# The cross-attention context of an eight-core kernel: transposed by TensorE instead of loaded transposed

## The chip, the cores and the metric

One Trainium2 chip runs the program on 8 cores at once, cores 0 to 3 on one die and 4 to 7 on the other. Every core has its own copy of all inputs in device memory; four cores share one batch row's context and each of them makes 32 of the row's 128 output tokens. Nothing is exchanged between cores. The metric is device time in microseconds (us) of the slowest core. Engines are TensorE (PE in the rows; PEld is its weight load), VectorE (DVE), ScalarE (ACT), GpSimd (POOL) and SyncE (SP), which here only issues transfers.

## What is computed

Three blocks with residuals run one after the other: cross-attention of 128 tokens over 2048 context rows of 128 values, a state-space block, and a mixture of experts. The change touches the inputs of the first:

```python
def _L0_xattn_ref(text_hidden, vision_tokens, vision_mask, Wq, Wk, Wv, Wo):
    q = (text_hidden @ Wq).reshape(B, T_text, 16, 128).transpose(0, 2, 1, 3)
    k = (vision_tokens @ Wk).reshape(B, T_vis, 8, 128).transpose(0, 2, 1, 3)
    v = (vision_tokens @ Wv).reshape(B, T_vis, 8, 128).transpose(0, 2, 1, 3)
    k, v = jnp.repeat(k, 2, axis=1), jnp.repeat(v, 2, axis=1)
    scores = jnp.einsum('bhtd,bhsd->bhts', q, k) / sqrt(128)
    scores = jnp.where(mask, scores, -jnp.inf)
    out = jnp.einsum('bhts,bhsd->bhtd', softmax(scores), v)
    return out.transpose(0, 2, 1, 3).reshape(B, T_text, 2048) @ Wo

x = x + _L0_xattn_ref(_layernorm(x), ctx_1024, mask, Wq, Wk, Wv, Wo)
x = x + _L0_attn_ref(_layernorm(x), ...)      # state-space block
x = x + _L0_ffn_ref(_layernorm(x), ...)       # 16 experts, 2 chosen, one shared
```

## The kernel before

Each core computes attention in 16 units `n` (one query head each); two units that share a key head form a pair `i`. Keys and values are never formed: the key weight is folded into the query (`fold_weights` and `project_q(0)` for pair 0, `project_q` and `fold_k` for later pairs), so scores are query times context directly, and the weighted sums of context are projected afterwards. Products in full precision are split: an operand becomes a rounded high part (`..._hi`, type fp32r) and a remainder (`..._lo`), and three products are summed.

So the context is needed in two layouts. `ctxT_hi`/`ctxT_lo` (128 features on the partitions, 2048 rows along each) is the moving operand of the scores in `bank_scores`, four banks `j` of 512 rows. `ctx_hi`/`ctx_lo` (rows on the partitions, 16 chunks of 128) is the stationary operand of the weighted sums in `context_high` and `context_low`. Before, both layouts come from device memory: the host passes the transposed copy `ctx_t` too. SP loads `ctxT_raw` in four transfers of 256 KB (line 269: 2 KB of one feature's row per partition), and later `ctx_raw` in one of 1 MB (line 272: sixteen pieces of 512 B per partition).

The program is written by hand, one instruction stream for each engine, with semaphores between them; each engine runs its stream strictly in the written order. The start, up to the first unit's scores, runs like this:

- SP issues, in this order: `x`, the four parts of `ctxT_raw`, the mask (broadcast to all partitions), the weights of pair 1 (`wqk[1]`), `ctx_raw`, the first output weights (`wvo[0]`), and, once pair 0's query is on PE's output, the rest. ACT issues `wqk[0]` itself.
- PE: 14 dummy transposes of an identity matrix that keep its clock up (`keep_clock`, WARM_START), `fold_weights(0)`, 4 dummies (WARM_FOLD), the transposes of the normalised `xn` (line 604), `fold_weights(1)`, `project_q(0)`, 4 dummies (WARM_Q), then the units.
- ACT: copy of folded weights (line 828), copy of `xnT` (line 830), `high_ctxT(0)` and `(1)` (line 821), `high_qk(0)`, `high_ctxT(2)` and `(3)`, half of the additive mask `pen` (line 839), then the exponentials of unit 0 (line 781).
- DVE: layer norm of `x`, the copy of the second folded half (line 1032), `ctxT_lo` of banks 0 and 1 (line 987), `qk_lo`, `ctxT_lo` of banks 2 and 3, the other half of `pen` (line 1040), then unit 0: `mask_bank` for four banks (line 996: scale, add the mask, keep the maximum), `unit_max` (line 1001), and the copy of pair 1's query `qT` out of PSUM (line 1061) before unit 1's banks. For all later pairs this copy is ACT's `take_q`.
- POOL: constants, the reciprocal root for the layer norm, then, once `ctx_raw` is there, `ctx_hi` and `ctx_lo` in two halves (lines 341 and 343).

PE's order after unit 0's four banks is `project_q(1)`, banks 0 and 1 of unit 1, `fold_k(1)` (needs `qT`), banks 2 and 3, and then the first `turn_probs` (line 442), which transposes unit 0's probabilities and needs its exponentials. From there the units repeat:

```python
bank_scores(n, 0); bank_scores(n, 1)
fold_k(1)
bank_scores(n, 2); bank_scores(n, 3)
turn_probs(0, 0); turn_probs(0, 1)
```

Of the kernel before, what the change touches and what calls it, by code (L numbers as in the profile page):

```python
# [16 lines left out]
P = 128  # L17
# [10 lines left out]
S = 2048  # L28
ST = S // P
BANK = 512  # L30
NB = S // BANK
# [25 lines left out]
HT_GROUP = (0, 1, 2, 2, 3, 3)  # L57
EPS = 1e-5

WARM_START, WARM_FOLD, WARM_Q, WARM_OUT, WARM_SSM, WARM_TURN, WARM_STEPS, WARM_SILU, WARM_Y, WARM_MOE = 14, 4, 4, 6, 22, 5, 2, 16, 2, 13  # L60


def cross_attention_ssm_moe(nc, x, live_row, ctx, ctx_t, mask, wqk, wvo, wv_t, win_t, small_by_row, small_by_head, wout_t, w1, w2, out):
    with ExitStack() as stack:
        def sem(name):
            return stack.enter_context(nc.semaphore(name))
# [4 lines left out]
        def sbuf_in(scope):  # L71
            return lambda name, shape, dt=F32: scope.enter_context(nc.sbuf_tensor(name, shape, dt))
# [34 lines left out]
        a_sb = sbuf_in(attn)  # L107
        pt = [a_sb("pt0", [P, ST, BANK], F32R)]
        with ExitStack() as staging:
            ctxT_raw = sbuf_in(staging)("ctxT_raw", [P, S])  # L110
            ctx_raw = sbuf_in(staging)("ctx_raw", [P, ST, P])
            mask_u8 = sbuf_in(staging)("mask_u8", [P, S], U8)
            xn = sbuf_in(staging)("xn", [P, D])
# [93 lines left out]


        x_in, mask_in, vec_in = sem("x_in"), sem("mask_in"), sem("vec_in")
        ctxT_in = [sem(f"ctxT_in{j}") for j in range(NB)]  # L210
        ctx_in, wvo_in = sem("ctx_in"), sem("wvo_in")
        wqk_in = [sem(f"wqk_in{buf}") for buf in range(2)]
        win_in, wout_in, w1_in, w2_in, out_sent = sem("win_in"), sem("wout_in"), sem("w1_in"), sem("w2_in"), sem("out_sent")

# [38 lines left out]
        def y_bank(s, h):  # L253
            return (sc_ps[:, 3 - 2 * h] if s == LAST else misc_ps[:, h * D:(h + 1) * D])[:, 0:D]

        def hT_bank(c):
            return (tr_ps[:, 0], tr_ps[:, 1], misc_ps, pv_ps)[HT_GROUP[c]]

# [5 lines left out]
        @block.sync  # L264
        def _(sp):
            sp.dma_start(x_sb[:], x).then_inc(x_in, 16)
            for j in range(NB):
                cols = slice(j * BANK, (j + 1) * BANK)
                sp.dma_start(ctxT_raw[:, cols], ctx_t[:, cols]).then_inc(ctxT_in[j], 16)
            sp.dma_start(mask_u8[:], mask.partition_broadcast(P)).then_inc(mask_in, 16)  # L270
            sp.dma_start(wqk_sb[:, 1], wqk[1]).then_inc(wqk_in[1], 16)
            sp.dma_start(ctx_raw[:], ctx.rearrange("(n p) v -> p n v", p=P)).then_inc(ctx_in, 16)
            sp.dma_start(wvo_sb[:], wvo[0]).then_inc(wvo_in, 16)
            sp.wait_ge(qk_ps, 1)
            sp.dma_start(wqk_sb[:, 0], wqk[2]).then_inc(wqk_in[0], 16)
            sp.dma_start(wv_last[:], wv_t).then_inc(wv_in, 16)
            sp.dma_start(by_row[:], small_by_row).then_inc(vec_in, 16)
            sp.dma_start(by_head[:].rearrange("p k h -> p (k h)"), small_by_head.partition_broadcast(P)).then_inc(vec_in, 16)
            sp.dma_start(live_cols[:], live_row.partition_broadcast(P)).then_inc(vec_in, 16)
            sp.dma_start(wout[:], wout_t.rearrange("(j p) n -> p j n", p=P)).then_inc(wout_in, 16)  # L280
            sp.dma_start(win[:], win_t.rearrange("(k p) n -> p k n", p=P)).then_inc(win_in, 16)
            sp.dma_start(w1_sb[:], w1.rearrange("(k p) g h -> p k g h", p=P)).then_inc(w1_in, 16)

            for i in range(1, NKV):
                if 2 <= i < LAST:
                    sp.wait_ge(qk_ps, i)
                    sp.dma_start(wqk_sb[:, (i + 1) % 2], wqk[i + 1]).then_inc(wqk_in[(i + 1) % 2], 16)
                sp.wait_ge(wvo_split, i)
                sp.dma_start(wvo_sb[:], wvo[i]).then_inc(wvo_in, 16)

            sp.wait_ge(pv, LAST)
            sp.dma_start(w2_sb[:], w2).then_inc(w2_in, 16)
            sp.wait_ge(res_ok, 1)
            sp.dma_start(out.rearrange("t (q c) -> q t c", q=PARTS), res[:]).then_inc(out_sent, 16)
            sp.wait_ge(out_sent, 16)

        @block.gpsimd
        def _(pool):
# [36 lines left out]
                    pool.tensor_tensor(yacc[:], yacc[:], y_new[:, h], ALU.add).then_inc(y_ok, 1)  # L335

            pool.memset(yacc[:], 0.0).then_inc(y_ok, 1)
            pool.wait_ge(ctx_in, 16)
            for half in range(2):
                ts = slice(half * ST // 2, (half + 1) * ST // 2)  # L340
                pool.tensor_tensor(ctx_hi[:, ts], ctx_raw[:, ts], zero[:].unsqueeze(2).broadcast_to([P, ST // 2, P]), ALU.add).then_inc(ctx_high, 1)
                pool.wait_ge(ctx_high, half + 1)
                pool.tensor_tensor(ctx_lo[:, ts], ctx_raw[:, ts], ctx_hi[:, ts].bitcast(F32), ALU.subtract).then_inc(ctx_low, 1)
# [45 lines left out]
        def _(pe):  # L389
# [5 lines left out]
            def fold_weights(h):  # L395

                pe.wait_ge(wqk_in[0], 16)
                for k in range(KT):
                    last = nc.tensor.matmul(sc_ps[:, h, k * P:(k + 1) * P], wqk_sb[:, 0, k * 2 * P + h * P:k * 2 * P + (h + 1) * P],
                                            wqk_sb[:, 0, KT * 2 * P:], start=True, stop=True)  # L400
                last.then_inc(fold_ps, 1)

            def project_q(p):

# [193 lines left out]
            pe.wait_ge(const_ok, 1)  # L598
            keep_clock(tr_ps[:, 1], WARM_START)
            fold_weights(0)  # L600
            keep_clock(tr_ps[:, 1], WARM_FOLD)
            pe.wait_ge(xn_ok, 1)
            for k in range(KT):
                last = nc.tensor.transpose(tr_ps[:, 0, k * P:(k + 1) * P], xn[:, k * P:(k + 1) * P], ident[:])
            last.then_inc(xnT_ps, 1)
            fold_weights(1)
            pe.wait_ge(xnT_ok, 1)
            project_q(0)
            keep_clock(tr_ps[:, 1], WARM_Q)
            for n in range(NU):  # L610
                if n % 2 == 0:
                    even_slot(n)
# [158 lines left out]
        def _(act):  # L771
# [44 lines left out]
                nc.scalar.copy(qk_hi[:, p % 2], misc_ps[:, 0:2 * P]).then_inc(qkhi_ok, 1)  # L816

            def high_ctxT(j):
                act.wait_ge(ctxT_in[j], 16)
                js = slice(j * BANK, (j + 1) * BANK)  # L820
                nc.scalar.copy(ctxT_hi[:, js], ctxT_raw[:, js]).then_inc(ctxT_high, 1)


            act.dma_start(wqk_sb[:, 0], wqk[0]).then_inc(wqk_in[0], 16)
# [1 line left out]

            act.wait_ge(fold_ps, 1)
            nc.scalar.copy(folded(0), sc_ps[:, 0, 0:KT * P].rearrange("p (k d) -> p k d", k=KT)).then_inc(fold_ok[0], 1)
            act.wait_ge(xnT_ps, 1)
            nc.scalar.copy(xnT[:], tr_ps[:, 0, 0:KT * P].rearrange("p (k t) -> p k t", k=KT)).then_inc(xnT_ok, 1)  # L830
            for j in range(2):
                high_ctxT(j)
            high_qk(0)
            for j in range(2, NB):
                high_ctxT(j)
# [5 lines left out]
            for n in range(NU):  # L841
# [10 lines left out]
                elif n == 3:  # L852
                    high_probs(2, 0)
                    high_probs(2, 1)
                    high_qk(2)
                    exponentials(n)
                    high_probs(2, 2)
                    high_probs(2, 3)
                elif u == 0:
                    if i >= 2:  # L860
                        high_outT(i - 2)
                    if n > 0:
                        high_probs(n - 1, 0)
                        high_probs(n - 1, 1)
                        high_probs(n - 1, 2)
                    if i >= 2:
                        high_v(i - 2)
                    if n > 0:
                        high_probs(n - 1, 3)
                    exponentials(n)  # L870
                    if 1 <= i < LAST:
                        take_q(i + 1)
                elif i == 0:
                    high_qk(1)
                    high_probs(0, 0)
                    high_probs(0, 1)
                    exponentials(n)
                else:
                    high_probs(n - 1, 0)
                    high_probs(n - 1, 1)  # L880
                    if i < LAST:
                        high_qk(i + 1)
                    high_probs(n - 1, 2)
                    high_probs(n - 1, 3)
                    exponentials(n)
                    if i == LAST:
                        high_outT(LAST - 1)
                    if i >= 2:
                        divide_y(i - 2)
# [84 lines left out]
        def _(dve):  # L974
# [52 lines left out]
            dve.wait_ge(x_in, 16)  # L1027
            normalise(xn, x_sb, 1, slice(0, P))


            dve.wait_ge(fold_ps, 2)
            nc.vector.tensor_copy(folded(1), sc_ps[:, 1, 0:KT * P].rearrange("p (k d) -> p k d", k=KT)).then_inc(fold_ok[1], 1)

            for j in range(NB):
                js = slice(j * BANK, (j + 1) * BANK)
                low_copy(ctxT_lo[:, js], ctxT_raw[:, js], ctxT_hi[:, js], ctxT_high, j + 1, ctxT_low)
                if j == 1:
                    low_qk(0)
            dve.wait_ge(mask_in, 16)
            nc.vector.tensor_scalar(pen[:, 0:S // 2], mask_u8[:, 0:S // 2], -1.0, -MASKED, ALU.add, ALU.mult).then_inc(pen_ok[0], 1)  # L1040
            for n in range(NU):
# [6 lines left out]
                if n == 3:  # L1048
# [6 lines left out]
                    low_probs(2, 2)  # L1055
                    low_probs(2, 3)
                    continue
                if n == 1:

                    dve.wait_ge(q_ps, 1)  # L1060
                    nc.vector.tensor_copy(qT[:], misc_ps[:, 0:2 * P]).then_inc(q_ok, 1)
                for j in range(NB):
                    if n == 1 and j == NB - 1:
                        low_qk(1)
# [240 lines left out]
```

## Time and profile before

| | |
|---|---|
| time, median of 3 runs | 184.4 us (184.23 to 184.45) |
| the profiled execution: its time | 184.75 us |
| its span on the slowest core, core 6 | 183.0 us |
| spans of cores 0 to 7 | 181.2, 179.6, 181.0, 180.3, 178.7, 182.0, 183.0, 179.9 us |
| PE busy on core 6 | 171.9 us (94%) |
| DVE, ACT, POOL busy on core 6 | 118.0, 102.0, 52.0 us |
| device memory read by core 6 | 16.02 MB |

The time of an execution is that of its slowest core, and it includes 1.75 us outside that core's span (184.75 less 183.0). PE is busy nearly everywhere; how far a core falls behind another is decided before PE becomes continuously busy, so the start is where the eight cores have to be read one by one.

### The profile page before, as it was taken

Reading aid. Unit: us, or ns where it says so; the run is one execution under the profiler, and the core shown is the slowest. Engines: PE = TensorE matmul, PEld = TensorE weight load, DVE = VectorE, ACT = ScalarE, POOL = GpSimd, SP = SyncE. Lnnn points to the kernel's source line nnn. Section 1 sums busy time; section 2 is a strip of 40 time slices with the busy share of each in tenths; the row PEclk is TensorE's granted clock in tenths of the full one; section 3 lists DMA queues with packets and bytes.
Section 4 is the critical chain, followed back from the end, with each engine's and each line's share of the span. In section 5 each row is a group of like instructions: output and inputs, shape, how many; then the busy total and the mean of one; then the engine's idle time right before and its main releaser. Section 6 shows DMA issues by size and latency. Waiting matters only on the chain.

```text
span 183.0 us, 3158 instructions; the slowest of 8 cores (178.7 to 183.0 us)
## 1 busy us (share of the span) xinstructions
PE 171.9 (94%) x1171; PEld 147.8 (81%) x1171; DVE 118.0 (64%) x386; ACT 102.0 (56%) x179; POOL 52.0 (28%) x68
## 2 busy tenths in 40 slices
PE   5939999999999999999999999999999999998872
PEld 5928888878888888898889888888889898985540
DVE  1348897669396848757694878496776545853541
ACT  2253668374658556584756485657648530764540
POOL 2100999225003700640082019004601331042000
PEclk9996999999999999999999999999999999999999
DMA  4998489941200030021004000200110980000000
GB/s 127 179 257 264 83 303 360 333 196 51 96 0 2 11 136 0 2 89 58 0 0 147 0 0 2 72 0 4 25 48 16 333 338 5 4 0 0 4 0 7
DMA packets 5635, 16.25 MB, mean 89 GB/s; under 512 B 756, under 2 KB 1780, under 8 KB 5236
## 3 DMA queue, kind: packets, MB, share of 16 engines
q1 hardware_dynamic: 5476, 15.72, 27.5%
q10 hardware_dynamic: 144, 0.33, 0.5%
q8 instruction: 9, 0.15, 0.3%
q14 instruction: 6, 0.05, 0.1%
HBM read 16.02 MB, written 0.03 MB: 88 GB/s over the span
## 4 chain that ended last, share of the span: by engine, by line
PE 85%; DMA 5%; DVE 4%; issue 2%; ACT 1%; POOL 1%; SPq 0%; POOLq 0%; DVEq 0%
PE tr_ps L442 15%; PE pv_ps L455 14%; PE sc_ps L432 8%; PE sc_ps L428 8%; PE sc_ps L429 8%; PE pv_ps L461 7%; DMA ctxT_raw<-in_ctx_t 5%; PE misc_ps L410 4%; PE sc_ps L455 2%; PE misc_ps L417 2%; PE sc_ps L657 2%; PE sc_ps L762 2%; PE misc_ps L391 1%; PE misc_ps L392 1%; PE misc_ps L393 1%
## 5 line engine op out<-in xcount | busy, mean ns | idle before, releaser
L776 ACT CAST pt<-tr_ps 128x512 fp32r<-128x512 f32 x64 | 36.7, 588 | 45.9 <-PE tr_ps L442 45.8
L1007 DVE TENSOR_TENSOR pt<-tr_ps,pt 128x512 fp32r<-128x512 f32 x64 | 43.3, 687 | 16.8 <-ACT pt L776 16.7
L996 DVE CUSTOM_DVE_ANT_0 probs<-sc_ps,pen 128x512 f32<-128x512 f32 x64 | 43.2, 686 | 16.6 <-issue 16.4
L455 PE MATMUL pv_ps<-pt,ctx_hi 128*128 128x512 f32 x112 | 44.0, 418 | 0.0
L442 PE MATMUL tr_ps<-ident,probs 128*128 128x128 f32 x256 | 37.4, 273 | 0.1
L442 PEld LDWEIGHTS tr_ps<-ident,probs 128*128 128x128 f32 x256 | 30.6, 140 | 6.1 <-issue 1.0
L781 ACT ACTIVATE probs<-probs,nmax 128x2048 f32<-128x2048 f32 x16 | 32.2, 2010 | 3.7 <-DVE nmax L1001 3.2
L428 PE MATMUL sc_ps<-ctxT_hi,qk_hi 128*128 128x512 f32 x64 | 29.0, 452 | 2.7 <-ACT qk_hi L816 2.7
L461 PE MATMUL pv_ps<-pt,ctx_lo 128*128 128x256 f32 x112 | 31.4, 280 | 0.0
L328 POOL TENSOR_TENSOR outT_lo<-outT,outT_hi 128x256 fp32r<-128x256 f32 x7 | 5.1, 729 | 78.7 <-ACT outT_hi L789 78.7
L432 PE MATMUL sc_ps<-ctxT_hi,qk_lo 128*128 128x512 f32 x64 | 25.8, 404 | 0.1
L429 PE MATMUL sc_ps<-ctxT_lo,qk_hi 128*128 128x512 f32 x64 | 25.6, 400 | 0.0
L455 PEld LDWEIGHTS pv_ps<-pt,ctx_hi 128*128 128x128 f32 x112 | 21.1, 188 | 3.9 <-issue 0.3
L461 PEld LDWEIGHTS pv_ps<-pt,ctx_lo 128*128 128x128 f32 x112 | 21.2, 190 | 0.5
L428 PEld LDWEIGHTS sc_ps<-ctxT_hi,qk_hi 128*128 128x128 f32 x64 | 12.2, 191 | 4.3 <-ACT qk_hi L816 2.9
L432 PEld LDWEIGHTS sc_ps<-ctxT_hi,qk_lo 128*128 128x128 f32 x64 | 12.3, 192 | 3.3 <-DVE qk_lo L987 0.5
L429 PEld LDWEIGHTS sc_ps<-ctxT_lo,qk_hi 128*128 128x128 f32 x64 | 12.4, 194 | 1.0
L335 POOL TENSOR_TENSOR yacc<-yacc,y_new 128x256 f32<-128x256 f32 x14 | 10.3, 739 | 6.0 <-ACT y_new L805 5.5
L324 POOL TENSOR_TENSOR wvo_lo<-wvo_sb,wvo_hi 128x640 fp32r<-128x640 f32 x7 | 11.0, 1567 | 0.6
L498 PE MATMUL tr_ps<-ident 128*128 128x128 f32 x52 | 8.7, 325 | 1.9 <-POOL ident L307 1.9
L498 PEld LDWEIGHTS tr_ps<-ident 128*128 128x128 f32 x52 | 7.6, 171 | 2.0 <-POOL ident L307 1.9
L410 PEld LDWEIGHTS misc_ps<-xnT,wqk_sb 128*128 128x128 f32 x64 | 8.6, 202 | 0.7 <-ACT xnT L830 0.2
(210 smaller groups left out, 228.1 us busy)
## 6 DMA issues: line engine op xcount, KB each, us to landing
w_sb<-in_w SPq DMA_DIRECT2D x1, 3072.0 KB, 12.8
w_sb<-in_w SPq DMA_DIRECT2D x1, 2992.0 KB, 21.5
wvo_sb<-in_wvo SPq DMA_DIRECT2D x8, 320.0 KB, 3.0
wqk_sb<-in_wqk SPq DMA_DIRECT2D x7, 320.0 KB, 4.4
win<-in_win_t SPq DMA_DIRECT2D x1, 1288.0 KB, 13.7
ctxT_raw<-in_ctx_t SPq DMA_DIRECT2D x4, 256.0 KB, 9.5
wout<-in_wout_t SPq DMA_DIRECT2D x1, 512.0 KB, 10.8
wqk_sb<-in_wqk ACTq DMA_DIRECT2D x1, 320.0 KB, 3.1
```

The costliest lines, as they stand in the source:

```text
L410: last = nc.tensor.matmul(misc_ps[:, h * P:(h + 1) * P], wqk_sb[:, p % 2, k * 2 * P + h * P:k * 2 * P + (h + 1) * P], xnT[:, k], start=(k ...
L428: nc.tensor.matmul(sc_ps[:, j], qk_hi[:, buf, cols], ctxT_hi[:, js], start=True, stop=False)
L429: nc.tensor.matmul(sc_ps[:, j], qk_hi[:, buf, cols], ctxT_lo[:, js], start=False, stop=False)
L432: nc.tensor.matmul(sc_ps[:, j], qk_lo[:, buf, cols], ctxT_hi[:, js], start=False, stop=True).then_inc(scores, 1)
L442: last = nc.tensor.transpose(tr_ps[:, g % 2, s * P:(s + 1) * P], probs[:, m % 2, t * P:(t + 1) * P], ident[:])
L455: nc.tensor.matmul(pv_bank(s).rearrange("p (z h t) -> p z h t", z=2, h=2)[:, :, heads], ctx_hi[:, t], pt[s % 2][:, t].rearrange("p (z h t) ...
L461: last = nc.tensor.matmul(pv_bank(s)[:, 0:2 * P], ctx_lo[:, t], pt[s % 2][:, t, 0:2 * P], start=False, stop=(t == ST - 1))
L498: nc.tensor.transpose(bank[:, 0:P], ident[:], ident[:])
L776: nc.scalar.copy(pt[(m // 2) % 2][:, 4 * g:4 * g + 4, c:c + P], tr_ps[:, g % 2].rearrange("p (s t) -> p s t", s=4)).then_inc(turned_hi, 1)
L781: nc.scalar.activation(probs[:, n % 2], probs[:, n % 2], ACT.Exp, bias=nmax[:, n % 2:n % 2 + 1], scale=1.0, accum_out=zsum[:, n:n + 1]).th ...
L996: nc.vector.tensor_tensor_reduce(probs[:, n % 2, js], sc_ps[:, j], pen[:, js], SCALE, -3e38, ALU.add, ALU.max, mx[:, n % 2, j:j + 1]).then ...
L1007: nc.vector.tensor_tensor(buf[:, t4, 2 * P + c:3 * P + c], tr_ps[:, g % 2].rearrange("p (s t) -> p s t", s=4), buf[:, t4, c:c + P].bitcast ...
```

## The change

The transposed copy is no longer loaded. `ctx_raw` comes first, in four transfers of 256 KB in the places of `ctxT_raw` (each partition now gets four pieces of 512 B in each), with a semaphore for each, and the transfer of 1 MB later in the queue is gone. PE transposes each part into a PSUM bank (`turn_context(j)`, four transposes of 128x128); the 8 dummy transposes of WARM_FOLD and WARM_Q go. ACT's `high_ctxT` and DVE's `low_ctxT` read the PSUM bank instead of SBUF. POOL can begin `ctx_hi` when the first two parts are there. The copy of pair 1's query moves from DVE to ACT, ahead of unit 0's exponentials.

```diff
+        def turned_ctx(j):
+            return (sc_ps[:, 2], sc_ps[:, 3], tr_ps[:, 1], tr_ps[:, 0])[j]
 ...
             for j in range(NB):
-                sp.dma_start(ctxT_raw[:, cols], ctx_t[:, cols]).then_inc(ctxT_in[j], 16)
+                sp.dma_start(ctx_raw[:, 4 * j:4 * j + 4], ctx[j * BANK:(j + 1) * BANK].rearrange("(n p) v -> p n v", p=P)).then_inc(ctx_in[j], 16)
             sp.dma_start(mask_u8[:], mask.partition_broadcast(P)).then_inc(mask_in, 16)
             sp.dma_start(wqk_sb[:, 1], wqk[1]).then_inc(wqk_in[1], 16)
-            sp.dma_start(ctx_raw[:], ctx.rearrange("(n p) v -> p n v", p=P)).then_inc(ctx_in, 16)
 ...
-            pool.wait_ge(ctx_in, 16)
             for half in range(2):
+                for j in (2 * half, 2 * half + 1):
+                    pool.wait_ge(ctx_in[j], 16)
 ...
+            def turn_context(j):
+                pe.wait_ge(ctx_in[j], 16)
+                for s in range(4):
+                    last = nc.tensor.transpose(turned_ctx(j)[:, s * P:(s + 1) * P], ctx_raw[:, 4 * j + s], ident[:])
+                last.then_inc(ctx_turned, 1)
 ...
             def high_ctxT(j):
-                act.wait_ge(ctxT_in[j], 16)
+                act.wait_ge(ctx_turned, j + 1)
                 js = slice(j * BANK, (j + 1) * BANK)
-                nc.scalar.copy(ctxT_hi[:, js], ctxT_raw[:, js]).then_inc(ctxT_high, 1)
+                nc.scalar.copy(ctxT_hi[:, js], turned_ctx(j)).then_inc(ctxT_high, 1)
 ...
+                    if n == 0:
+                        take_q(1)
                     exponentials(n)
 ...
-                if n == 1:
-                    dve.wait_ge(q_ps, 1)
-                    nc.vector.tensor_copy(qT[:], misc_ps[:, 0:2 * P]).then_inc(q_ok, 1)
```

PE at the start of the program, before:

```order
L498 MATMUL tr_ps<-ident 128x128 x14
L399 MATMUL sc_ps<-wqk_sb 128x128 x2
L498 MATMUL tr_ps<-ident 128x128 x4
L604 MATMUL tr_ps<-ident,xn 128x128 x2
L399 MATMUL sc_ps<-wqk_sb 128x128 x2
L410 MATMUL misc_ps<-xnT,wqk_sb 128x128 x4
L498 MATMUL tr_ps<-ident 128x128 x4
L428 MATMUL sc_ps<-ctxT_hi,qk_hi 128x512
```

The same place now:

```order
L506 MATMUL tr_ps<-ident 128x128 x14
L400 MATMUL sc_ps<-wqk_sb 128x128 x2
L408 MATMUL sc_ps<-ident,ctx_raw 128x128 x4
L612 MATMUL tr_ps<-ident,xn 128x128 x2
L400 MATMUL sc_ps<-wqk_sb 128x128 x2
L408 MATMUL sc_ps<-ident,ctx_raw 128x128 x4
L418 MATMUL misc_ps<-xnT,wqk_sb 128x128 x4
L408 MATMUL tr_ps<-ident,ctx_raw 128x128 x8
L436 MATMUL sc_ps<-ctxT_hi,qk_hi 128x512
```

The four turns (L408) stand where the dummies (L498) stood and before and after `project_q(0)` (L410, now L418); PE waits in order, so `project_q(0)` now stands behind the arrival of part 1 and the first scores behind that of part 3.

ACT from the folded weights to unit 0's exponentials, before:

```order
L828 COPY wqk_sb<-sc_ps 128x2x128
L830 COPY xnT<-tr_ps 128x256
L821 CAST ctxT_hi<-ctxT_raw 128x512 x2
L816 CAST qk_hi<-misc_ps 128x256
L821 CAST ctxT_hi<-ctxT_raw 128x512 x2
L839 ACTIVATE pen<-mask_u,masked_bias 128x1024
L781 ACTIVATE probs,zsum<-probs,nmax 128x2048
```

The same place now:

```order
L838 COPY wqk_sb<-sc_ps 128x2x128
L831 CAST ctxT_hi<-sc_ps 128x512
L841 COPY xnT<-tr_ps 128x256
L831 CAST ctxT_hi<-sc_ps 128x512
L826 CAST qk_hi<-misc_ps 128x256
L831 CAST ctxT_hi<-tr_ps 128x512 x2
L849 ACTIVATE pen<-mask_u,masked_bias 128x1024
L822 COPY qT<-misc_ps 128x256
L791 ACTIVATE probs,zsum<-probs,nmax 128x2048
```

The first cast (L821, now L831) stands ahead of the copy of `xnT`, and the query copy (L822) stands ahead of the exponentials (L791).

## Rows read from the trace of the kernel before

**Rows 1.** Cores: span of a core, and its mean granted TensorE clock.

```profile
core 4: 178.7 us, clock 1.000
core 6: 183.0 us, clock 0.991
```

**Rows 2.** Chain that ended last, core 6, first 40 us: start, us, what.

```profile
1.69 9.37 DMA ctxT_raw<-in_ctx_t
...
13.54 0.24 PE sc_ps L429
...
14.46 0.43 PE sc_ps L429
...
21.06 0.87 PE tr_ps L442 x8
```

**Rows 3.** The same chain on core 4, first 30 us.

```profile
0.79 3.89 DMA x_sb<-in_x
...
7.13 0.45 PE sc_ps L399 x4
7.59 1.21 PE misc_ps L410 x8
...
10.97 0.69 DVE pen L1040
...
16.93 0.87 PE tr_ps L442 x8
```

**Rows 4.** Stretches, core 7: us, five engines' busy us, clock, DMA share, GB/s.

```profile
0.00:3.00 3.00, 1.11 (x5) 1.11 (x6) 0.00 (x0) 1.28 (x1) 1.16 (x13) 1.00 0.18 39
3.00:5.00 2.00, 2.00 (x11) 1.74 (x9) 0.00 (x0) 0.00 (x0) 0.00 (x0) 1.00 0.96 308
5.00:7.00 2.00, 1.84 (x9) 1.53 (x8) 1.17 (x4) 0.37 (x1) 0.82 (x2) 1.00 0.88 147
...
11.00:13.00 2.00, 2.00 (x9) 1.65 (x10) 1.96 (x5) 1.06 (x2) 0.00 (x0) 1.00 1.01 314
```

**Rows 5.** Timeline, core 6: start, us, issuing queue, what.

```profile
4.64 1.47 SPq L272 DMA_DIRECT2D ctx_raw<-in_ctx  x1
```

**Rows 6.** Costliest groups of the page: xcount, then busy us, mean ns, idle before.

```profile
L776 ACT CAST pt<-tr_ps 128x512 fp32r<-128x512 f32 x64 | 36.7, 588 | 45.9 <-PE tr_ps L442 45.8
L1007 DVE TENSOR_TENSOR pt<-tr_ps,pt 128x512 fp32r<-128x512 f32 x64 | 43.3, 687 | 16.8 <-ACT pt L776 16.7
L996 DVE CUSTOM_DVE_ANT_0 probs<-sc_ps,pen 128x512 f32<-128x512 f32 x64 | 43.2, 686 | 16.6 <-issue 16.4
```

**Rows 7.** Timeline of DVE, core 7: start, us, line, idle before and its releaser.

```profile
5.08 0.43 DVE L977 BATCH_NORM_STATS2 stats<-x_sb 128x6 f32<-128x256 f32 x1 [5.08 <-DMA x_sb<-in_x]
```

**Rows 8.** Timeline of DVE, core 0, around unit 0's masking.

```profile
13.35 0.69 DVE L1040 TENSOR_SCALAR pen<-mask_u 128x1024 bf16<-128x1024 uint8 x1 [0.16 <-DMA mask_u<-in_mask]
14.09 0.69 DVE L996 CUSTOM_DVE_ANT_0 probs<-sc_ps,pen 128x512 f32<-128x512 f32 x1
...
16.67 0.16 DVE L1001 TENSOR_REDUCE nmax<-mx 128x1 f32<-128x4 f32 x1
16.75 0.42 DVE L1061 COPY qT<-misc_ps 128x256 f32<-128x256 f32 x1
```

**Rows 9.** Timeline of ACT, core 0: unit 0's exponentials.

```profile
16.86 2.01 ACT L781 ACTIVATE probs<-probs,nmax 128x2048 f32<-128x2048 f32 x1 [2.37 <-DVE nmax L1001]
18.78 0.18 ACT L781 ACTIVATION_READ_ACCUMULATOR probs<-probs,nmax 128x1 f32 x1
```

**Rows 10.** Chain that ended last, core 0.

```profile
19.31 0.87 PE tr_ps L442 x8
```

**Rows 11.** Timeline of POOL, core 6: the split of the context.

```profile
18.58 1.89 POOL L341 TENSOR_TENSOR ctx_hi<-ctx_raw,zero 128x1024 fp32r<-128x1024 f32 x1 [13.08 <-DMA ctx_raw<-in_ctx]
20.55 2.40 POOL L343 TENSOR_TENSOR ctx_lo<-ctx_raw,ctx_hi 128x1024 fp32r<-128x1024 f32 x1
22.89 1.90 POOL L341 TENSOR_TENSOR ctx_hi<-ctx_raw,zero 128x1024 fp32r<-128x1024 f32 x1
```

More of the change, by code:

```diff
@@ L58 @@
 EPS = 1e-5
-WARM_START, WARM_FOLD, WARM_Q, WARM_OUT, WARM_SSM, WARM_TURN, WARM_STEPS, WARM_SILU, WARM_Y, WARM_MOE = 14, 4, 4, 6, 22, 5, 2, 16, 2, 13
+WARM_START, WARM_OUT, WARM_SSM, WARM_TURN, WARM_STEPS, WARM_SILU, WARM_Y, WARM_MOE = 14, 6, 22, 5, 2, 16, 2, 13
 def cross_attention_ssm_moe(nc, x, live_row, ctx, ctx_t, mask, wqk, wvo, wv_t, win_t, small_by_row, small_by_head, wout_t, w1, w2, out):
@@ L109, in cross_attention_ssm_moe @@
         with ExitStack() as staging:
-            ctxT_raw = sbuf_in(staging)("ctxT_raw", [P, S])
             ctx_raw = sbuf_in(staging)("ctx_raw", [P, ST, P])
@@ L209, in cross_attention_ssm_moe @@
         x_in, mask_in, vec_in = sem("x_in"), sem("mask_in"), sem("vec_in")
-        ctxT_in = [sem(f"ctxT_in{j}") for j in range(NB)]
-        ctx_in, wvo_in = sem("ctx_in"), sem("wvo_in")
+        ctx_in = [sem(f"ctx_in{j}") for j in range(NB)]
+        wvo_in, ctx_turned = sem("wvo_in"), sem("ctx_turned")
         wqk_in = [sem(f"wqk_in{buf}") for buf in range(2)]
@@ L267, in _ @@
             for j in range(NB):
-                cols = slice(j * BANK, (j + 1) * BANK)
-                sp.dma_start(ctxT_raw[:, cols], ctx_t[:, cols]).then_inc(ctxT_in[j], 16)
+                sp.dma_start(ctx_raw[:, 4 * j:4 * j + 4], ctx[j * BANK:(j + 1) * BANK].rearrange("(n p) v -> p n v", p=P)).then_inc(ctx_in[j], 16)
             sp.dma_start(mask_u8[:], mask.partition_broadcast(P)).then_inc(mask_in, 16)
             sp.dma_start(wqk_sb[:, 1], wqk[1]).then_inc(wqk_in[1], 16)
-            sp.dma_start(ctx_raw[:], ctx.rearrange("(n p) v -> p n v", p=P)).then_inc(ctx_in, 16)
             sp.dma_start(wvo_sb[:], wvo[0]).then_inc(wvo_in, 16)
@@ L600, in _ @@
             fold_weights(0)
-            keep_clock(tr_ps[:, 1], WARM_FOLD)
+            turn_context(0)
             pe.wait_ge(xn_ok, 1)
@@ L606, in _ @@
             fold_weights(1)
+            turn_context(1)
             pe.wait_ge(xnT_ok, 1)
             project_q(0)
-            keep_clock(tr_ps[:, 1], WARM_Q)
+            turn_context(2)
+            turn_context(3)
             for n in range(NU):
@@ L828, in _ @@
             nc.scalar.copy(folded(0), sc_ps[:, 0, 0:KT * P].rearrange("p (k d) -> p k d", k=KT)).then_inc(fold_ok[0], 1)
+            high_ctxT(0)
             act.wait_ge(xnT_ps, 1)
             nc.scalar.copy(xnT[:], tr_ps[:, 0, 0:KT * P].rearrange("p (k t) -> p k t", k=KT)).then_inc(xnT_ok, 1)
-            for j in range(2):
-                high_ctxT(j)
+            high_ctxT(1)
             high_qk(0)
@@ L1028, in _, with low_ctxT @@
             normalise(xn, x_sb, 1, slice(0, P))
+            def low_ctxT(j):
+                js = slice(j * BANK, (j + 1) * BANK)
+                low_copy(ctxT_lo[:, js], turned_ctx(j), ctxT_hi[:, js], ctxT_high, j + 1, ctxT_low)
+            low_ctxT(0)
             dve.wait_ge(fold_ps, 2)
             nc.vector.tensor_copy(folded(1), sc_ps[:, 1, 0:KT * P].rearrange("p (k d) -> p k d", k=KT)).then_inc(fold_ok[1], 1)
[L1034 to L1038, printed above, removed]
+            low_ctxT(1)
+            low_qk(0)
+            low_ctxT(2)
+            low_ctxT(3)
             dve.wait_ge(mask_in, 16)
```

## The prediction

> **What bounds the kernel now.** I read the cores first, then the chain of waits of several cores, then the stretches and timelines of the start.
>
> The spans differ by over 4 us: 178.7 on core 4, 183.0 on core 6 [rows 1]. The chain shows where. On core 6 PE's first turn of probabilities (line 442) starts at 21.06, on core 4 at 16.93 [rows 2, 3]. Span less that start is 161.9 and 161.8. From the first turn on PE works without a break and every core needs the same time; so the span is the start of the first turn plus 161.85, and only the start of the program is to be predicted, on the core that is last in it.
>
> Core 6 waits there for the transposed context: part 1, issued at about 1.7, is there at 11.06 [rows 2]. Nothing before that is short of an engine. Then PE's clock falls: scores matmuls take 0.43 instead of 0.24 us (six such steps in the chain, 14.04 to 16.59) [rows 2], which is the lower of its two levels and the 0.991 of the mean clock. Core 4 is the picture of a core that doesn't wait for context: its chain runs from the landing of x (0.79 + 3.89 = 4.68) over `fold_weights(1)` and `project_q(0)` to the mask half `pen` at 10.97 and the first turn at 16.93 [rows 3]. On core 0 the mask's transfer, behind the context in the queue, is what `pen` waits for (13.35) [rows 8].
>
> **The change part by part.**
>
> *Transfers.* The first megabyte in SP's queue stays a megabyte; only its pieces change, from 2 KB strips 8 KB apart to 512 B rows that together are one unbroken block. The trace has both kinds. On core 7 the engines move 147 GB/s between 5 and 7 us, when strips are in flight, at a busy share of 0.88, and 314 GB/s between 11 and 13, largely the later `ctx_raw` in 512 B pieces, at 1.01 [rows 4]. That gives 3.4 us for the megabyte at the higher rate and 7.1 at the lower. I take the higher, as it belongs to the same bytes in the same pieces. By 5.0 us core 7 has moved 3 x 39 + 2 x 308 = 733 KB, of which x and `wqk[0]` are 459; the remaining 775 KB need 2.5 us, so the last byte of part 3 moves at 7.5 and that of part 1 at 5.8. A part counts as landed when the last DMA engine is through with it: x and `wqk[0]` had been moved by 4.1 at these rates, yet x landed at 5.08 [rows 4, 7], a lag of 1.0. I add 1.2 as an estimate (core 6's part 1 lagged far more): part 1 at 7.0, part 3 at 8.7, and the mask within about 1.5 us behind it. SP's issue of all 16 chunks took 1.47 us [rows 5], so a quarter costs about 0.4, as does a strip transfer; nothing waits for SP.
>
> The Trainium skill ("DMA: Bandwidth & Descriptors", section "Why small descriptors are slow") speaks against this: each packet carries a fixed overhead of about 3 cycles, so small descriptors load slower; by its figures I estimate 19/16 against 67/64, some 13% more time than the strips took, and core 6's part 1 would come after 11.06. Here the 512 B rows moved at twice the strips' rate, so the trace does not agree; it would make the third rival below likelier.
>
> *The path from x.* With context early, every core follows core 4's chain, and the last is the one with the latest x: core 7, 5.08 [rows 7]. On core 4 `pen` starts 10.97 - 4.70 = 6.27 after x. Now `turn_context(1)` stands between `fold_weights(1)` and `project_q(0)`: four transposes, half of a row of eight at 0.87, so 0.44. `turn_context(0)` lies in PE's wait for `xn`, where four dummies stood; it costs nothing unless part 0 is later than about 6.6, then it delays all behind it. After `project_q(0)` (x + 2.90 + 0.44 + 1.21 = x + 4.55) come turn 2 (0.44), ACT's cast of bank 2 from PSUM (0.59), DVE's two subtractions of banks 2 and 3 (about 0.65 each, start to start) [rows 6], and handovers of some 0.07: `pen` is ready at x + 6.95, on core 7 at 12.03. So these turns cost 0.7 us against core 4's chain, while turn 3 lies beside ACT and DVE. Casts and subtractions from PSUM take 588 and 687 ns [rows 6], no more than from SBUF.
>
> *POOL beside `pen`.* The split of the context now starts at part 1's landing, 7.0 instead of 18.58, and POOL's four operations run back to back: the second starts 1.97 after the first, the third at 4.31 and ends at 6.21 [rows 11]. So at 12.03 POOL is in its third (11.31 to 13.21). What `pen` costs beside it no row shows. From one side: DVE's bank masks run at 686 ns all through, POOL busy or not [rows 6], so nothing. From the other: `pen` turns 1024 elements in the 0.69 us that the bank mask needs for 512 [rows 8], SBUF to SBUF, so it uses more of the paths into SBUF than any DVE row that ran beside POOL, and might wait for the running operation, up to 2.40 us. Since `pen` is of the second kind, I take the wait to the end of the running operation: 1.18.
>
> The skill ("SBUF — State Buffer", section "Who interferes with whom") states this as a rule: VectorE in a two-port mode and GpSimd lock a shared pair of ports, and whoever comes second blocks for the whole instruction. No row of this trace shows it; by it the sum has the 1.18, without it the first rival holds.
>
> *The query copy.* On DVE it stood between `unit_max` and unit 1 (16.75, 0.42), and PE's `fold_k` waited for it. On ACT it lies in idle time ahead of the exponentials, whose maximum comes later; it can hold them only if `wqk[1]` lands over 2 us late. On core 0 the first turn came 19.31 - 14.09 = 5.22 after the first bank mask [rows 8, 10]. Now unit 0's exponentials are last: 18.78 + 0.18 is 4.87 after it [rows 8, 9], with the handover 4.95. DVE is nearly full in the next microseconds and may give some back: I take 5.0, a gain of 0.2, with bounds 4.95 and 5.22.
>
> *Sum, core 7:* `pen` at 13.21, first bank mask 0.74 later (13.35 to 14.09 on core 0) 13.95, first turn 18.95, span 180.8. That is 2.2 below core 6's 183.0, so 182.55 against this execution's 184.75. The runs' median lies 0.35 lower, at 184.4: forecast 182.2 us.
>
> **The rivals.**
>
> *No wait beside POOL.* For: no DVE row waited for POOL's work. Against: `pen`'s double pace. 1.18 less: 181.0.
>
> *`pen` waits behind all of POOL's split.* If POOL's queued operations each get in ahead, `pen` starts after the fourth, 2 x 4.31 = 8.62 after part 1. The last core is then that with the latest part 1, about 8.0: `pen` at 16.6, first turn 22.4, span 184.2, time 185.6. Slower. It decides from about 15.7 on, that is with part 1 at 7.1 or later. Against: POOL itself waits for its own result between operations, which lets DVE in.
>
> *The context comes no earlier.* The slow stretch may belong to eight cores starting at once and not to the strips. Then core 6 has part 1 at 11.06 again, and now PE's turn (0.44), `project_q(0)` (1.21), turn 2 (0.44), cast and subtractions (1.9) all follow it: `pen` at 15.1, first turn 20.8, 184.05; with up to 0.4 behind POOL and the lower clock, as now, 6 x 0.19 = 1.1 more. Middle 184.6. For: the rate fell from 308 to 147 GB/s just when all cores had begun on their context [rows 4], and no row has 512 B pieces at 5 us.
>
> *The clock.* With the dummies gone PE idles for part 0 and part 1, and the clock may come up later or fall as on core 6: 1.1 on the forecast, 183.3. Against: later, between 8 and 13 us, PE now has more work.
>
> **How the numbers follow.** Forecast 0.45 (181.7 to 182.9), no wait 0.19, behind all of POOL 0.11, context no earlier 0.17, clock 0.08. The range 180.8 to 184.9 takes in the first two, the clock and most of the third; the upper half of "no earlier" and the second rival are left out. Faster than 184.03 (0.2%, about what a measurement of this kernel can tell from no change): 0.45 + 0.19 + 0.08 + 0.03 of "no earlier" = 0.75; same 0.06 of it plus 0.01 = 0.07; slower 0.08 of it and 0.10 = 0.18.
>
> **What would show it.** In the changed profile: POOL's `ctx_hi` starting near 7 on all cores (context early) or near 11 on some; the first turn near 19, with 161.85 behind it; spans of the cores closer together, as x decides and not the context; `pen` starting at the end of a POOL operation, or right behind the fourth subtraction; first bank mask to first turn 5.0. I am wrong if part 1 still lands after 9 us on some core, or if the stretch behind the first turn is no longer 161.85, because POOL's or DVE's earlier work disturbs it.

## The result, and the profile after

The changed kernel is slower. Its median is 187.4 us (187.0 to 187.6, four runs) against 184.3 for the kernel before on the same chip: a ratio of 1.020 (95% interval 1.017 to 1.024; the two medians alone give 1.017). The prediction, 182.2 with a range of 180.8 to 184.9, has the wrong sign. Here and below medians take in all executions, while ratios are those on record for executions in the fast state (of e3's ten, for instance, three at 187.2 to 187.6 are left out), so the two differ somewhat.

The cores, as in [rows 1]:

```profile
core 2: 184.4 us, clock 0.991
...
core 4: 181.2 us, clock 0.996
core 5: 184.0 us, clock 0.991
core 6: 185.9 us, clock 0.987
```

The other four lie at 181.4 to 181.9. The forecast had the spans closer together, with the arrival of `x` setting them; instead three cores (2, 5 and 6) stand out, at a lower mean clock.

The chain that ended last on core 6, as in [rows 2], and on core 4, as in [rows 3] (start, us, what):

```profile
2.80 11.03 DMA ctx_raw<-in_ctx
...
13.88 1.12 PE tr_ps L408 x4
14.99 0.43 PE sc_ps L436
...
18.91 0.04 DVE probs L1008
...
21.69 2.10 ACT probs L791 x2
23.80 0.04 issue
23.84 1.09 PE tr_ps L450 x8
```

```profile
2.80 8.32 DMA ctx_raw<-in_ctx
11.12 0.04 issue
11.16 0.67 PE tr_ps L408 x4
...
13.08 1.06 DVE pen L1054
14.14 0.04 issue
14.19 0.04 DVE probs L1008
...
19.11 1.09 PE tr_ps L450 x8
```

On every core the chain now begins with the last context part. It lands at 11.64, 11.61, 13.40, 11.01, 11.12, 13.11, 13.83 and 11.46 us (cores 0 to 7); the forecast was 8.7. Span less first turn is 185.9 - 23.84 = 162.1 on core 6 and 181.2 - 19.11 = 162.1 on core 4, so all of the loss lies ahead of the first turn.

What the transfers do meanwhile, in stretches of core 0 (as in [rows 4]: five engines' busy us, clock, DMA share, GB/s):

```profile
5.00:7.00 2.00, 1.82 (x11) 1.50 (x11) 0.88 (x4) 0.39 (x2) 0.82 (x2) 1.00 1.11 298
7.00:9.00 2.00, 1.97 (x16) 1.66 (x15) 1.17 (x3) 1.43 (x3) 1.36 (x1) 1.00 0.88 90
9.00:11.00 2.00, 0.83 (x8) 0.59 (x6) 1.49 (x3) 0.96 (x2) 1.92 (x2) 1.00 0.82 104
```

Up to 7 us the context moves at 298 GB/s (248 to 308 on the eight cores), close to the 314 forecast, in the pieces of 512 B that were thought to be the question. Then, with the engines still busy (0.88, 0.82), the rate falls to 90 and 104. Cores 2, 5 and 6, the three latest, fall too (100 to 125 between 7 and 9 us); cores 1, 3, 4 and 7 keep 218 to 247. By 7 us most of the context is over; the next transfer in the queue is the mask, 128 reads of the same 2 KB.

DVE and POOL on core 6 around `pen` (DVE's half of it, here and below), as in [rows 8, 11] (start, us, engine, line):

```profile
16.25 2.62 DVE L1054 TENSOR_SCALAR pen<-mask_u 128x1024 bf16<-128x1024 uint8 x1
18.91 0.69 DVE L1008 CUSTOM_DVE_ANT_0 probs<-sc_ps,pen 128x512 f32<-128x512 f32 x1
```

```profile
8.33 1.89 POOL L342 TENSOR_TENSOR ctx_hi<-ctx_raw,zero 128x1024 fp32r<-128x1024 f32 x1 [2.76 <-DMA ctx_raw<-in_ctx]
...
15.94 2.39 POOL L344 TENSOR_TENSOR ctx_lo<-ctx_raw,ctx_hi 128x1024 fp32r<-128x1024 f32 x1
18.28 0.75 POOL L346 TENSOR_SCALAR_AFFINE_SELECT after<-after 128x128 f32<-128x128 f32 x1
```

The same two on core 2, where `pen` comes first:

```profile
15.36 0.68 DVE L1054 TENSOR_SCALAR pen<-mask_u 128x1024 bf16<-128x1024 uint8 x1
```

```profile
15.50 2.77 POOL L344 TENSOR_TENSOR ctx_lo<-ctx_raw,ctx_hi 128x1024 fp32r<-128x1024 f32 x1
```

On core 6 `pen` takes 2.62 us instead of 0.69 and ends 0.54 after POOL's `ctx_lo` (15.94 + 2.39 = 18.33). On cores 1, 3, 4 and 7 it takes 0.93 to 1.56 and ends 0.55 or 0.56 after POOL's third operation; on cores 0, 2 and 5 it takes 0.68 or 0.69.

So on core 6 the 5.08 us from the landing of part 3 (13.83) to the first bank mask (18.91) have three parts: 2.69 that core 2 needs as well (13.40 to 16.09), 0.46 for a slow turn 3 (1.12 instead of 0.66 us, the granted clock falling to 0.50 between 14 and 17 us), and 1.93 for `pen`.

### The profile page after: what moved, and what is told of

It reads as the page before. It is cut to its first block, busy times and chain, and to the rows that moved or that the text cites. A ratio compares the mean times of both kernels' runs of the same rounds, so it can differ in the third digit from the quotient of the medians.

```text
span 185.9 us, 3175 instructions; the slowest of 8 cores (181.2 to 185.9 us)
## 1 busy us (share of the span) xinstructions
PE 173.8 (94%) x1179; PEld 149.6 (80%) x1179; DVE 119.5 (64%) x385; ACT 102.4 (55%) x180; POOL 52.5 (28%) x68
## 4 chain that ended last, share of the span: by engine, by line
PE 82%; DMA 6%; DVE 4%; issue 3%; ACT 1%; SPq 1%; POOL 1%; POOLq 0%; DVEq 0%
PE tr_ps L450 15%; PE pv_ps L463 14%; PE sc_ps L436 8%; PE sc_ps L437 8%; PE sc_ps L440 8%; PE pv_ps L469 7%; DMA ctx_raw<-in_ctx 6%; PE misc_ps L418 3%; PE sc_ps L463 2%; PE sc_ps L667 1%; PE sc_ps L772 1%; PE misc_ps L425 1%; PE misc_ps L394 1%; PE misc_ps L393 1%; PE misc_ps L392 1%
## 5 line engine op out<-in xcount | busy, mean ns | idle before, releaser
L791 ACT ACTIVATE probs<-probs,nmax 128x2048 f32<-128x2048 f32 x16 | 32.1, 2009 | 2.1 <-DVE nmax L1013 1.6
L322 POOL TENSOR_TENSOR wvo_hi<-wvo_sb,zero 128x640 fp32r<-128x640 f32 x7 | 8.8, 1256 | 0.0
L506 PE MATMUL tr_ps<-ident 128*128 128x128 f32 x44 | 7.0, 321 | 1.9 <-POOL ident L307 1.9
L418 PE MATMUL misc_ps<-xnT,wqk_sb 128*128 128x128 f32 x64 | 8.7, 281 | 0.0
```

The costliest lines, as they stand in the source:

```text
L418: last = nc.tensor.matmul(misc_ps[:, h * P:(h + 1) * P], wqk_sb[:, p % 2, k * 2 * P + h * P:k * 2 * P + (h + 1) * P], xnT[:, k], start=(k ...
L791: nc.scalar.activation(probs[:, n % 2], probs[:, n % 2], ACT.Exp, bias=nmax[:, n % 2:n % 2 + 1], scale=1.0, accum_out=zsum[:, n:n + 1]).th ...
```

## The experiments

The theories: M, the mask's 128 reads of one row hold up the end of the context; S, later F, the context's small pieces lose against what is in flight beside them; V, eight cores that load a megabyte at once are slow at its end, whatever stands behind it; L, `pen` waits for POOL's running operation; C, part of the loss is PE's clock. Ratios are against the kernel before on the same chip, with 95% intervals; the changed kernel's is 1.020.

**e1: a mask row for each partition.**

```diff
-            sp.dma_start(mask_u8[:], mask.partition_broadcast(P)).then_inc(mask_in, 16)
+            sp.dma_start(mask_u8[:], mask).then_inc(mask_in, 16)
...
-        mask=mask[b],
+        mask=np.tile(mask[b], (P, 1)),
```

> The changed kernel, but the mask is passed 128 times over and each partition reads a row of its own: the same 256 KB in the same place of the queue, and no longer 128 reads of one 2 KB row. Theory M (the 128 reads of one row, which all cores now make while the context's last part is in flight, hold that part back): mask packets go from a median of about 300 ns on the disturbed cores to about 84 ns, part 3 lands near 9 on all cores instead of 11.0 to 13.8, the first turn of probabilities starts at 19 to 20, time 182.5 to 184. Theory S (pieces of 512 B leave some DMA engines behind) and theory V (eight cores that load a megabyte at once are slow at the end, whatever stands behind it): part 3 still at 11 to 14 on some cores, 186.5 to 188.

185.6 us, 1.011 (1.008 to 1.014): about half of the loss is gone. Stretches of core 0, then the last context part on the latest core, core 2:

```profile
7.00:9.00 2.00, 2.00 (x16) 1.78 (x14) 0.96 (x2) 1.33 (x3) 1.61 (x1) 1.00 0.88 274
9.00:11.00 2.00, 1.19 (x9) 0.91 (x8) 1.26 (x4) 1.07 (x3) 1.92 (x2) 1.00 0.71 183
```

```profile
2.80 9.41 DMA ctx_raw<-in_ctx
```

The same bytes in the same place of the queue now move at 274 instead of 90 GB/s at the same busy share (158 to 314 on the eight cores). The trace's records of the mask's packets (2 KB each) say the same: between 7 and 9 us their median took 229 to 594 ns on cores 0, 2, 5 and 6 of the changed kernel and 84 to 95 ns on the others; in e1 it is 84 ns on all. But part 3 lands at 10.6 to 12.2 on the six cores that wait for it, not near 9: M is a part of the answer, by the time about half.

**e2: the mask issued when part 3 has landed**, behind the weights of pair 1.

```diff
+            sp.dma_start(wqk_sb[:, 1], wqk[1]).then_inc(wqk_in[1], 16)
+            sp.wait_ge(ctx_in[NB - 1], 16)
             sp.dma_start(mask_u8[:], mask.partition_broadcast(P)).then_inc(mask_in, 16)
-            sp.dma_start(wqk_sb[:, 1], wqk[1]).then_inc(wqk_in[1], 16)
```

> The changed kernel, but SP issues the mask only once part 3 of the context has landed, behind the weights of pair 1. Theory M: part 3 lands near 9 on all cores, the mask near 11.5, still ahead of the fourth subtraction; first turn 19 to 20 except where the mask's landing decides, time 182.5 to 184.5. Theories S and V: part 3 lands at 11 to 14 on some cores as in the changed kernel, the mask 2 us behind it, time 187 to 189.

187.75 us, 1.020 (1.016 to 1.025), so by its time alone it speaks for the rivals S and V. Its chain on core 0 says otherwise:

```profile
2.80 6.87 DMA ctx_raw<-in_ctx
...
9.69 6.30 DMA mask_u<-in_mask
```

With no mask in flight part 3 lands at 9.3 to 10.3 on all cores. The time doesn't fall because the mask itself takes 4.1 to 6.4 us, not the 2 expected, and now ends the wait; on seven cores PE, idle until then, also needs 5.39 to 6.79 from the first bank mask to the first turn instead of 4.92.

**e9: as e2, with a mask row for each partition** (the two edits together).

> As e2 (the mask is issued once part 3 has landed), with a mask row of its own for each partition. In e2 the mask landed 4.1 to 6.4 us after its issue, with the context out of the way. Theory M (many reads of one row are slow by themselves): now 2 to 2.5 us after its issue, near 12 on all cores, pen starts at 12 to 12.5, time 183.5 to 185. Rival (the mask is slow because the next weights are in flight beside it): still 4 to 6 us, time 187 to 188.

183.75 us, 1.000 (0.997 to 1.003). The same chain on core 0:

```profile
2.80 6.63 DMA ctx_raw<-in_ctx
...
9.45 2.78 DMA mask_u<-in_mask
```

The mask lands 2.7 to 3.2 us after its issue where the chains show it. From e2 to e9 only the rows that are read differ, so the many reads of one row are what is slow, and not the weights in flight beside them. With e1, M is shown.

**e3: context in pieces of 2 KB.** Each partition reads four consecutive rows; the rows' order within a part changes in both layouts alike (the mask, all ones here, would have to be reordered with them).

```diff
-ctx[j * BANK:(j + 1) * BANK].rearrange("(n p) v -> p n v", p=P)
+ctx[j * BANK:(j + 1) * BANK].rearrange("(p n) v -> p n v", p=P)
```

> The changed kernel, but each partition reads four consecutive context rows of a part, one piece of 2 KB instead of four of 512 B (the rows stand in another order within a part, the same in both layouts). Theory S: part 3 lands near 9 on all cores, 182.5 to 184. Theories M and V: part 3 at 11 to 14 on some cores, time 186.5 to 188.

184.2 us, 1.002 (0.999 to 1.006). PE waits for part 3 on core 4 alone, and there it lands at 10.29:

```profile
2.65 7.64 DMA ctx_raw<-in_ctx
```

The context is in time although the mask is still read from one row. So the larger pieces alone bring back nearly all of the loss. V is not borne out: in e2 and e3 eight cores still load the megabyte at once.

**e5: as e1, the mask rows cut into pieces of 512 B too.**

```diff
+            sp.dma_start(mask_u8[:].rearrange("p (n v) -> p n v", n=NB), mask.rearrange("n p v -> p n v")).then_inc(mask_in, 16)
...
+        mask=np.tile(mask[b].reshape(NB, 1, BANK), (1, P, 1)),
```

> The changed kernel with a mask row of its own for each partition, as in e1, and that row cut into four pieces of 512 B, the size of the context's pieces. In e1 part 3 still landed at 10.6 to 12.3 on six cores, with mask packets of 2 KB behind it in the queue; in e2, with no mask in flight, at 9.3 to 10.3. Theory F (an engine that still has small pieces to read gets less than its share beside engines that already read large ones): with small mask pieces part 3 lands near 10, time 184 to 185. Rival (the mask's bytes hold the context back whatever their pieces): part 3 as in e1, 10.6 to 12.3, time 185.6; if small pieces are slow as such, later still.

183.9 us, 1.000 (0.996 to 1.005). Part 3 on core 6, the latest of the cores that wait for it:

```profile
2.80 8.31 DMA ctx_raw<-in_ctx
```

Making the mask's pieces smaller brings the context earlier: on the six cores that wait for it, it comes at 9.8 to 11.1 instead of 10.6 to 12.2. This is what theory F says, each time from one trace; that the ratio falls from 1.011 to 1.000 is clear of the intervals.

**e6: e3 and e1 together.**

> Context in pieces of 2 KB (e3) and a mask row of its own for each partition (e1). Theory: two separate causes, reads of one row and pieces smaller than what is in flight beside them. With 2 KB pieces part 3 was in time already (waited for on one core, 10.3), so the mask's rows change little: 183.5 to 184.3. Rival (the mask's single row still sets the last core through the context or the mask itself): 182 to 183.

184.3 us, 1.002 (0.998 to 1.005), as e3: with 2 KB context pieces the mask's rows bring nothing that this can tell.

**e4: POOL's split after `pen`.**

```diff
+            pool.wait_ge(pen_ok[0], 1)
             for half in range(2):
```

> The changed kernel, but POOL begins the split of the context only when DVE's half of pen is made. Theory L (pen, which takes 0.69 us alone, lasts until POOL's running operation ends): pen takes 0.69 on every core, up to 1.9 less than on core 6 of the changed kernel; part 3 lands as late as there, so the time falls by 0.5 to 1.9, to 185.5 to 187. Rival (pen is slow for another reason, the late context say): pen still takes 0.9 to 2.6 on five cores, time 187.4.

186.7 us, 1.015 (1.007 to 1.023), within the expected 185.5 to 187. On all cores `pen` takes 0.68, as on core 6:

```profile
13.07 0.68 DVE L1055 TENSOR_SCALAR pen<-mask_u 128x1024 bf16<-128x1024 uint8 x1
```

So POOL's operation is what lengthened it. The fall in time itself is within its uncertainty.

**e7: e3 and e4 together.**

> Context in pieces of 2 KB (e3), and POOL's split of the context only once DVE's half of pen is made (e4). Theory L (pen waits for POOL's running operation): pen takes 0.69 on all cores instead of 0.68 to 2.18, the slowest cores gain 0.4 to 1.2 and the time is 183.0 to 183.8. Rival (pen's wait is hidden on the last core): 184.2.

183.3 us, 1.000 (0.996 to 1.004). `pen` takes 0.68 or 0.69 everywhere; the intervals of e3 and e7 overlap, so a gain is not shown, only the wait gone.

**e10: dummies in the wait for part 3.**

```diff
             turn_context(2)
+            keep_clock(pv_ps, 24)
             turn_context(3)
```

> The changed kernel with 24 dummy transposes (about 2.6 us) between turn 2 and turn 3, so that PE doesn't idle while part 3 is late. Theory C (part of the loss is PE's clock, which falls on the cores that wait over 2 us for part 3: scores at 0.43 instead of 0.23, first bank mask to first turn 6.28 instead of 4.93): the clock stays up, 4.9 to 5.0 from first mask to first turn on all cores, the time falls by 0.7 to 1.4 to 186.0 to 186.7. Rival (the clock is a side effect, the landing alone sets the end; or the dummies hold up turn 3 as long as they save): 187.0 to 188.

186.2 us, 1.011 (1.006 to 1.016). In the changed kernel, core 2 has its first bank mask at 16.09 and its first turn at 22.37, 6.28 later, straight behind scores; core 4 needs 4.92. With the dummies every core needs 4.93, the slowest, core 1, among them: 17.76 and 22.69. PE's row of the first turn, first on core 2 of the changed kernel, then on core 1 of e10, where it now waits for the exponentials alone:

```profile
22.37 1.03 PE L450 MATMUL tr_ps<-ident,probs 128*128 128x128 f32 x8
```

```profile
22.69 1.09 PE L450 MATMUL tr_ps<-ident,probs 128*128 128x128 f32 x8 [0.69 <-ACT probs L792]
```

So the clock costs 1.35 us from mask to turn on cores 2 and 5 of the changed kernel, where a late part 3 leaves PE idle. What that is in time is only roughly known: the intervals lie just apart (up to 1.016, from 1.017), and the medians give 1.014 against 1.017. The dummies themselves delay turn 3 to 12.35 or later, on core 1 to 13.94.

**e8: the kernel before with the query copy on ACT.**

> The kernel before with one part of the change: pair 1's query is copied by ACT ahead of unit 0's exponentials, not by DVE. Prediction's term: from the first bank mask to the first turn 5.0 instead of 5.22, so 0.2 less, a ratio of 0.999. Rival (ACT's copy delays the exponentials): no gain or up to 0.4 more.

183.8 us, 0.997 (0.993 to 1.002): not told from no change. In the timeline of core 0 the first turn follows the first bank mask by 4.94 instead of 5.06 (14.09 to 19.15; the chain of [rows 10] lists the same turns from 19.31 on), but the eight turns, now waiting for the exponentials, take 1.09 instead of 1.03: 6.03 to their end against 6.09.

**e11: e7 with 19 instead of 14 dummies at the start.** In e3's trace PE on core 3 idles for its weights and then runs slowly for five microseconds:

```profile
6.04 1.22 PE L400 MATMUL sc_ps<-wqk_sb 128*128 128x128 f32 x4 [0.91 <-DMA wqk_sb<-in_wqk]
7.06 1.10 PE L408 MATMUL sc_ps<-ident,ctx_raw 128*128 128x128 f32 x4
...
9.23 1.06 PE L408 MATMUL sc_ps<-ident,ctx_raw 128*128 128x128 f32 x4
```

> e7 (context in 2 KB pieces, POOL's split after pen) with 19 instead of 14 dummies at the start. On cores whose weights land late PE idled for up to 0.9 us and then ran the turns at 1.06 instead of 0.60, some 1.5 us in all up to the first scores. Theory (that slow spell sets the last core in some executions): 0.3 to 1.0 less than e7, 182.3 to 183.0, a ratio of 0.992 to 0.997. Rival (the arrival of x sets the last core, or the dummies delay the weights' fold as much as they save): as e7, 183.3.

183.2 us, 0.995 (0.991 to 0.998). Faster than before, but its interval overlaps that of e7, so the share of the dummies stays open.

**e12: e11 with a mask row for each partition.**

> e11 with a mask row of its own for each partition as well. If the mask's single row still slows the context, x or the mask in some executions: 0.3 to 1.0 below e11. If not: as e11.

182.3 us, 0.992 (0.989 to 0.995). The cores now lie within 1.1 us of each other; the last and the first, and a row from the start of the chain of each, core 2's first:

```profile
core 2: 180.5 us, clock 1.000
...
core 6: 179.4 us, clock 0.998
```

```profile
1.90 4.31 PE tr_ps L507 x19
```

```profile
0.80 4.31 DMA x_sb<-in_x
```

Only core 6's chain begins with `x`. That of the last core begins with the 19 dummies, behind which PE begins to fold the weights at 6.21.

**e13: the kernel before with a mask row for each partition.**

> The kernel before with a mask row of its own for each partition. Theory (the single row hurts the changed kernel because the context's loads now end together on all cores; in the kernel before the mask's packets took a median of 84 ns, as 2 KB from separate rows do): no difference, a ratio of 0.997 to 1.003. Rival (the mask's row slowed the kernel before as well, on the core that waits for part 1 last): 0.5 to 1.5 us less, 0.992 to 0.997, and the gain of e12 is the mask's.

182.4 us, 0.993 (0.990 to 0.997): the rival. In the kernel before DVE's half of `pen` waited for the mask on cores 0, 2 and 5, until 13.15 to 13.35 (core 0 in [rows 8]); here it does on none, and starts on core 0 at 11.64:

```profile
11.64 0.69 DVE L1040 TENSOR_SCALAR pen<-mask_u 128x1024 bf16<-128x1024 uint8 x1
```

So nearly all of e12's gain is to be had without the change. Against e13 e12 is 0.992 / 0.993 = 0.999, which the intervals don't tell from 1.

## Why the prediction was wrong, step by step

- *The start of the first turn decides, with 161.85 behind it:* held, 161.8 to 162.1 on all cores.
- *Transfers:* **this step failed.** The rate was about right (298 GB/s in 512 B pieces on core 0, 314 forecast) and so was the early half: POOL's `ctx_hi`, which needs parts 0 and 1, starts at 7.4 to 8.3. The part that was wrong is the estimate "I add 1.2" for the last DMA engine, "part 1 at 7.0, part 3 at 8.7": part 3 came 2.3 to 5.1 later. The lag was taken from x and `wqk[0]`, whose end lies beside more context, and not from the end of the queue's context, which lies beside the mask. The runs put two causes in its place: the mask's reads of one row (1.020 to 1.011, e1) and 512 B pieces beside larger ones (1.011 to 1.000, e5). They don't simply add up: with larger pieces alone, the mask still read from one row, the ratio is already 1.002 (e3). The step also counted the mask at "about 1.5 us" behind part 3: in e2, with the context out of the way, it took 4.1 to 6.4. The sign named for being wrong, part 1 after 9 us, did not show (POOL, which waits for it, began at 8.33 at the latest): it looked at the wrong part. The row that warned of it was [rows 8]: on core 0 of the kernel before, `pen` waited for the mask until 13.35, 10 us after its issue. I read it as the mask standing behind slow context; e13 shows that the mask's own reads had their share.
- *The small pieces:* the Trainium skill ("DMA: Bandwidth & Descriptors", section "Why small descriptors are slow") was cited as speaking against the change by a fixed overhead per packet, an estimated 13%. These runs don't show that cost as a rate: between 5 and 7 us the 512 B pieces move at 248 to 308 GB/s on the eight cores, and the 2 KB pieces of e3 at 181 to 292. Larger pieces gain all the same, by the earlier landing of the last part.
- *The path from x:* not reached, since the context was last on all cores. In e12 it decides on core 6 alone, the earliest: `x` lands at 5.11 and `pen` starts at 11.74, 6.6 after it, where the forecast was 6.95; the last there is core 2, behind its dummies. In e5's trace it does set the last core, as the step had it: on core 5 `x` lands at 6.14 and `pen` starts at 14.31, 8.2 after it, with PE at the lower clock on the way (granted 0.50 between 9 and 11 us).
- *`pen` beside POOL:* the mechanism held and the bound was right; 1.18 was taken, 0 to 1.93 measured (2.62 - 0.69). Its size depends on where in POOL's operation `pen` falls, and on the last core it fell early in the longest one, because part 3's landing starts both. This was close: on cores 2 and 5 `pen` started 0.14 ahead of POOL's `ctx_lo` and waited for nothing, on core 6 0.31 behind it, less than the 0.46 that the slow turn 3 had cost. The Trainium skill's rule ("SBUF — State Buffer", section "Who interferes with whom") agrees with the rows: on core 6 `pen` comes second and outlasts POOL's operation, and on the other seven cores POOL's `ctx_lo` runs into `pen` and takes 2.71 to 2.77 instead of 2.34 to 2.39.
- *The query copy:* 4.93 from first mask to first turn where 5.0 was forecast; but the 5.22 that it was to replace came from the chain, and in the timeline, where the 4.93 is read, it is 5.06. The turns behind it take 0.06 longer, so e8's trace shows a net 0.06, not 0.2.
- *The rivals:* "context comes no earlier" had the sign but not the way: half of the context did come early, and 184.6 was too low because part 3, not part 1, was late. "No wait beside POOL" is refuted by e4, "behind all of POOL's split" by cores 1, 3, 4 and 7, where `pen` got in between POOL's third operation and its fourth. "The clock" was priced at 1.1 alone and came on top of the late context: against it stood that PE has more work between 8 and 13 us, but on cores 2, 5 and 6 PE waited 2.3 to 2.8 us for part 3. Where e10 keeps the clock up, the ratio is 1.011 instead of 1.020. The two were treated as exclusive, and one brings the other about.

## What to carry to other kernels

A load that is moved earlier ends next to whatever stands behind it in the queue, so read the landing of the last part off what will be in flight beside it, not off the mean rate. A broadcast from one row of device memory is not a cheap load because its source is small (e2 and e9: 4.1 to 6.4 us against 2.7 to 3.2): give every partition its own copy where it is on the path. And before a change is credited with a gain, try its by-product alone on the kernel before (here e13).

## What the runs showed of the hardware that was not expected

- 128 reads of one 2 KB row, made on each of eight cores at the same time, land 4.1 to 6.4 us after their issue; the same bytes from 128 rows in 2.7 to 3.2 (e2, e9). While they are in flight in the changed kernel, the rate of four cores falls to 90 to 125 GB/s, on core 0 to 90 at a DMA share of 0.88, against 274 at the same share with 128 rows (e1); why the other four keep 218 to 247 is open.
- Pieces of 512 B moved no slower than pieces of 2 KB between 5 and 7 us (248 to 308 GB/s on the eight cores, 181 to 292 in e3), but the last of them land later when larger pieces follow (10.6 to 12.2 us in e1, 9.8 to 11.1 in e5). That the share is dealt out by pieces was only argued; no run shows how an engine is served.
- PE's transposes ran at half pace (1.06 to 1.10 us for four instead of 0.60) after 0.91 us of idleness, in e3 on core 3, while the granted clock of that stretch stood at 1.00: the slow stretch is seen there in the instructions' times alone. On core 6 of the changed kernel turn 3 took as long (1.12), and there the granted clock shows it.
